# A depthwise convolution's taps dealt anew: half a tap per tile, three taps in the first 18 tiles, on TensorE

### What does this kernel compute?

```python
x = x + L0(group_norm(x))                      # bilinear shift, then a 1x1 convolution
h = concat(haar_dwt(group_norm(x)))            # 512 channels of 128x128
h = gelu(batchnorm(conv1x1(h, w_c1, b_c1)))    # 128 channels
res = h
o = dwconv3x3(h, dw_w, dw_b)                   # nine taps per channel, zero padding
o = layernorm_chw(o, gn_g, gn_b)               # over a whole image
o = conv1x1(gelu(conv1x1(o, pw1_w, pw1_b)), pw2_w, pw2_b)
h = o + res
h = gelu(batchnorm(conv1x1(h, w_c2, b_c2)))    # 512 channels
return x + haar_idwt(h)
```

### What does the change do?

The PSUM pair of a tile gets its taps from ScalarE, then TensorE, then VectorE. TensorE multiplies h, shifted by the tap, with a diagonal matrix of the tap's weights. From tile 18 on it does the lower-numbered half (4 of 8 rows) of tap (0, 1), and VectorE the other half; in tiles 0 to 17 it does the taps (0, 0), (0, 1) and (0, 2) whole, so that VectorE has three taps and GpSimd two. In those tiles three pairs of banks take turns, the third being the pair of the old tiles' convolutions, and the first old tile waits for tile 17. GpSimd's sum has two buffers. In ScalarE's list the product for GpSimd is made one step later, ahead of the old tile's Gelu, and the square of a finished tile one step later, behind it.

```diff
...
@@ -24,8 +25,12 @@
 NT = HH // TROWS
 ACT_TAP = (1, 1)
 POOL_TAPS = [(1, 0), (1, 2), (0, 0)]
-DVE_TAPS = [(0, 1), (0, 2), (2, 0), (2, 1), (2, 2)]
+PE_TAP = (0, 1)
+PE_ROWS = TROWS // 2
+DVE_TAPS = [(0, 2), (0, 1), (2, 0), (2, 1), (2, 2)]
 EARLY = 3
+HEAD = 18
+HEAD_PE_TAPS = [(0, 0), (0, 1), (0, 2)]
 TILES = B * NT
 RING = 20
 OLD_LAG = RING - 1
...
@@ -135,7 +141,8 @@
         a_buf = cut(TILE)
         hT_buf = [cut(4 * (P + 1)).rearrange("p (k c) -> p k c", k=4) for _ in range(2)]
         o_squares = cut(TILE // 2).bitcast(BF16)
-        pool_a, pool_b, pool_sum = (cut(TILE) for _ in range(3))
+        pool_a, pool_b = (cut(TILE) for _ in range(2))
+        pool_sum = [cut(TILE) for _ in range(2)]
 
         at[0] = 0
         h2_in = [cut(TILE) for _ in range(2)]
@@ -157,9 +164,17 @@
 
         ps_gram = ps[:, 3, 0:P + 1]
 
+        def dw_base(t):
+
+            return (4, 6, 0)[t % 3] if t < HEAD else 4 + 2 * (t % 2)
+
+        def dw_before(t):
+
+            return next((k for k in range(t - 1, -1, -1) if dw_base(k) == dw_base(t)), None)
+
         def dw(t):
 
-            return ps[:, 4 + 2 * (t % 2):6 + 2 * (t % 2), :].rearrange("p a (r c) -> p (a r) c", c=HW)
+            return ps[:, dw_base(t):dw_base(t) + 2, :].rearrange("p a (r c) -> p (a r) c", c=HW)
 
         def flat(block):
             return block.rearrange("p r c -> p (r c)")
@@ -175,19 +190,44 @@
 
             return TROWS - 1 if dy == 2 and t % NT == NT - 1 else TROWS
 
-        def h_tile(t, dy=1, dx=1):
+        def h_tile(t, dy=1, dx=1, first=0, last=TROWS):
 
             r = 1 + t % RING * TROWS + dy - 1
-            return h_rows[:, r + top(t, dy):r + end(t, dy), dx:dx + HW]
+            return h_rows[:, r + max(first, top(t, dy)):r + min(last, end(t, dy)), dx:dx + HW]
+
+        def pe_taps(t):
+
+            return [(tap, half) for tap in HEAD_PE_TAPS for half in range(2)] if t < HEAD else [(PE_TAP, 0)]
+
+        def pool_taps(t):
+            return POOL_TAPS[:2] if t < HEAD else POOL_TAPS
+
+        def pool_ops(t):
+
+            return 2 * len(pool_taps(t)) - 2
+
+        def pool_done(t):
+
+            return sum(pool_ops(k) for k in range(t + 1))
+
+        def dve_taps(t):
+
+            if t < HEAD:
+                return [(tap, 0) for tap in DVE_TAPS if tap not in HEAD_PE_TAPS]
+            return [(tap, PE_ROWS if tap == PE_TAP else 0) for tap in DVE_TAPS]
+
+        def early(t):
+            return 2 if t < HEAD else EARLY
 
         def tap_weight(dy, dx):
             return taps[:, 3 * dy + dx:3 * dy + dx + 1]
 
         def tap_order(s):
 
-            late = [(s - 2, i) for i in range(EARLY, len(DVE_TAPS) + 1)]
-            early = [(s - 1, i) for i in range(EARLY)]
-            return [(t, i) for pair in zip(late, early) for t, i in pair if 0 <= t < TILES]
+            late = [(s - 2, i) for i in range(early(s - 2), len(dve_taps(s - 2)) + 1)]
+            soon = [(s - 1, i) for i in range(early(s - 1))]
+            pairs = itertools.zip_longest(late, soon)
+            return [op for pair in pairs for op in pair if op and 0 <= op[0] < TILES]
 
         TAP_COUNT = {}
         for s_ in range(TILES + 2):
...
@@ -414,23 +454,24 @@
                                    ALU.mult, ALU.add).then_inc(pool_step, 1)
 
             for t in range(TILES):
-                n = t * POOL_OPS
+                n = pool_done(t - 1)
                 pool.wait_ge(h_ready, nth(t))
                 if t:
                     pool.wait_ge(pool_step, n)
                 pool_tap(pool_a, t, POOL_TAPS[0])
                 pool.wait_ge(product_made, t + 1)
 
-                if t:
-                    pool.wait_ge(dw_acc, o_made(t - 1))
+                if t >= 2:
+                    pool.wait_ge(dw_acc, o_made(t - 2))
                 pool.wait_ge(pool_step, n + 1)
-                pool.tensor_tensor(pool_sum, pool_a, pool_b, ALU.add).then_inc(pool_step, 1)
-                pool.wait_ge(pool_step, n + 2)
-                pool_tap(pool_a, t, POOL_TAPS[2])
-                pool.wait_ge(pool_step, n + 3)
-                first, last = top(t, POOL_TAPS[2][0]) * HW, end(t, POOL_TAPS[2][0]) * HW
-                pool.tensor_tensor(pool_sum[:, first:last], pool_sum[:, first:last], pool_a[:, first:last],
-                                   ALU.add).then_inc(pool_step, 1)
+                pool.tensor_tensor(pool_sum[t % 2], pool_a, pool_b, ALU.add).then_inc(pool_step, 1)
+                if len(pool_taps(t)) > 2:
+                    pool.wait_ge(pool_step, n + 2)
+                    pool_tap(pool_a, t, POOL_TAPS[2])
+                    pool.wait_ge(pool_step, n + 3)
+                    first, last = top(t, POOL_TAPS[2][0]) * HW, end(t, POOL_TAPS[2][0]) * HW
+                    total = pool_sum[t % 2][:, first:last]
+                    pool.tensor_tensor(total, total, pool_a[:, first:last], ALU.add).then_inc(pool_step, 1)
 
             def store_image(b, n):
                 with pool.Fori(0, NG) as g:
@@ -630,15 +671,18 @@
             def put_tap(t):
 
                 act.wait_ge(h_ready, nth(t))
-                if t >= 2:
-                    act.wait_ge(dw_acc, o_made(t - 2))
+                if t == 0:
+
+                    act.wait_ge(primed, 2)
+                if dw_before(t) is not None:
+                    act.wait_ge(dw_acc, o_made(dw_before(t)))
                 nc.scalar.activation(dw(t), h_tile(t, *ACT_TAP), ACT.Copy,
                                      scale=tap_weight(*ACT_TAP)).then_inc(dw_put, 1)
 
             def make_product(t):
 
                 if t:
-                    act.wait_ge(pool_step, (t - 1) * POOL_OPS + 2)
+                    act.wait_ge(pool_step, pool_done(t - 2) + 2)
                 nc.scalar.activation(rows(pool_b), h_tile(t, *POOL_TAPS[1]), ACT.Copy,
                                      scale=tap_weight(*POOL_TAPS[1])).then_inc(product_made, 1)
 
@@ -662,8 +706,12 @@
                 q = s - OLD_LAG
                 if s < TILES:
                     make_h(s)
+                if 0 <= s - 1 < TILES:
+                    make_product(s - 1)
                 if 0 <= q < TILES:
                     make_a(q)
+                if 0 <= s - 3 < TILES and (s - 3) % NT != NT - 1:
+                    square_o(s - 3)
                 if q >= 1:
                     copy_hT(q - 1, 0)
                 b = norm_step(s)
@@ -674,9 +722,7 @@
                     put_tap(s)
                 if q >= 1:
                     copy_hT(q - 1, 1)
-                if s < TILES:
-                    make_product(s)
-                if 0 <= s - 2 < TILES:
+                if 0 <= s - 2 < TILES and (s - 2) % NT == NT - 1:
                     square_o(s - 2)
 
             act.wait_ge(var_ready, 3 * B + 2)
@@ -813,9 +859,11 @@
 
                 if q % NT == 0:
                     pe.wait_ge(w_ready, q // NT + 1)
-                if q == TAIL + 1:
+                if q == 0:
+                    pe.wait_ge(dw_acc, o_made(HEAD - 1))
+                elif q == TAIL + 1:
                     pe.wait_ge(dw_acc, o_made(TILES - 1))
-                elif q:
+                else:
 
                     pe.wait_ge(h2_ready, nth(q - 2 if q > TAIL else q - 1))
                 for half in range(2):
@@ -860,7 +908,20 @@
                 pe.wait_ge(counter, n)
                 mm(out, weights[:, :], vec, start=False, stop=True, skip_group_check=True).then_inc(made, 1)
 
+            def add_pe_taps(t):
+
+                pe.wait_ge(dw_put, nth(t))
+                for tap, half in pe_taps(t):
+                    rows_ = h_tile(t, *tap, 4 * half, 4 * half + 4)
+                    first = max(0, top(t, tap[0]) - 4 * half) * HW
+                    last = mm(ps[:, dw_base(t) + half, first:], tap_diag[:, HEAD_PE_TAPS.index(tap), :], rows_,
+                              start=False, stop=True, skip_group_check=True)
+                last.then_inc(pe_tapped, 1)
+
             pe.wait_ge(bn1_ready, 1)
+            for bank in (0, 1, 4, 5, 6, 7):
+                last = prime(bank)
+            last.then_inc(primed, 1)
             for s in range(TILES + OLD_LAG + 2):
                 q = s - OLD_LAG
                 b, after = norm_step(s), norm_step(s - 1)
@@ -885,6 +946,8 @@
                 if 1 <= q <= TILES:
                     turn_h2(q - 1, 1)
                     gram_half(q - 1, 0)
+                if s < TILES:
+                    add_pe_taps(s)
 
 
             pe.wait_ge(cov_ready, 1)
@@ -977,6 +1040,8 @@
             tt(c1H[:, 2, :], bands[:, 1, :], bands[:, 3, :], ALU.add)
             done(tt(c1H[:, 3, :], bands[:, 1, :], bands[:, 3, :], ALU.subtract))
             done(ts(c1H[:, :, :], c1H[:, :, :], 0.5, None, ALU.mult))
+            for n, tap in enumerate(HEAD_PE_TAPS):
+                ts(tap_diag[:, n, :], ident[:, :], tap_weight(*tap), None, ALU.mult)
             nc.vector.memset(gram[:, :], 0.0).then_inc(setup_done, 1)
             dve.wait_ge(setup_done, 1)
             SETUP_STEPS = 23
@@ -1227,26 +1292,26 @@
 
```

(26 more changed lines are left out.)

### What does the profiler show before the change?

One profiled execution on the slowest core, in us unless ns is written; L12 is line 12 of the kernel. 1 busy time (PEld: TensorE's weight loads), 2 busy tenths in 40 slices (PEclk: granted clock), 3 DMA queues, 4 the chain that ended last, 5 costly groups with the idle time before them and its releaser, 6 DMA issues.

```text
span 5567.3 us, 54045 instructions
## 1 busy us (share of the span) xinstructions
PE 4574.4 (82%) x12292; PEld 2104.5 (38%) x12292; DVE 4818.3 (87%) x4463; ACT 4172.1 (75%) x5706; POOL 1108.8 (20%) x779
## 2 busy tenths in 40 slices
PE   1889999999999999999961777777897777777775
PEld 0334444444444444444420444444553222222222
DVE  6999898988989889899739999999939888888887
ACT  4887777777777777777635777777749888888887
POOL 0000000000000000000028777777601111111111
PEclk6999999999999999999985999999999999999998
DMA  8999999999999999999972333333219999999999
GB/s 338 370 360 409 426 425 425 415 426 426 417 426 416 426 425 417 423 370 392 355 257 72 118 117 117 117 119 121 99 25 216 237 235 236 236 236 235 237 235 224
DMA packets 256299, 1610.74 MB, mean 289 GB/s; under 512 B 30256, under 2 KB 30640, under 8 KB 92336
## 3 DMA queue, kind: packets, MB, share of 16 engines
q1 hardware_dynamic: 164016, 1005.35, 45.5%
q0 software_dynamic: 36864, 268.45, 23.2%
q10 hardware_dynamic: 55296, 335.57, 14.4%
HBM read 946.55 MB, written 662.70 MB: 289 GB/s over the span
## 4 chain that ended last, share of the span: by engine, by line
PE 35%; DMA 23%; DVE 16%; POOL 12%; issue 7%; ACT 3%; DVEq 0%; POOLq 0%; ACTq 0%; SPq 0%
DMA out_x<-arena 18%; PE ps L753 13%; PE ps L741 11%; PE ps L736 10%; POOL arena L427 5%; POOL arena L432 5%; DMA arena<-in_x 4%; DVE arena L1249 2%; DVE arena L1112 2%; POOL arena L413 2%; ACT arena L698 2%; DVE arena L1098 2%; DVE arena L1362 2%; DVE arena L1127 1%; DVE ps L1238 1%
## 5 line engine op out<-in xcount | busy, mean ns | idle before, releaser
L909 PE MATMUL ps<-arena,c2T 128*128 128x512 f32 x2048 | 1023.3, 651 | 367.4 <-ACT arena L691 365.1
L741 PE MATMUL ps<-arena 128*128 128x512 f32 x2048 | 965.1, 595 | 24.9 <-DVE arena L1127 24.9
L753 PE MATMUL ps<-arena 128*128 128x512 f32 x2048 | 963.8, 614 | 15.8 <-DVE small L1076 13.8
L736 PE MATMUL ps<-arena 128*128 128x512 f32 x1920 | 913.2, 598 | 43.2 <-DVE arena L1047 22.8
L413 POOL TENSOR_SCALAR arena<-arena,taps 128x1024 f32<-128x1024 f32 (+1 forms) x256 | 285.6, 1116 | 2918.5 <-ACT arena L609 2887.1
L489 ACT ACTIVATE arena<-ps,small 128x1024 f32<-128x1024 f32 x512 | 568.0, 1109 | 321.6 <-PE ps L741 321.0
L1238 DVE SCALAR_TENSOR_TENSOR ps<-arena,taps,ps 128x1024 f32<-128x1024 f32 (+1 forms) x640 | 784.0, 1282 | 6.7 <-ACT ps L635 6.0
L691 ACT ACTIVATE arena<-ps,small 128x512 f32<-128x512 f32 x1024 | 713.7, 778 | 97.8 <-DVE arena L1354 89.8
L1098 DVE SCALAR_TENSOR_TENSOR arena<-arena,shift 128x2048 f32<-128x2048 f32 x256 | 601.6, 2350 | 200.9 <-DMA arena<-in_x 150.9
L909 PEld LDWEIGHTS ps<-arena,c2T 128*128 128x128 f32 x2048 | 401.4, 205 | 988.6 <-ACT arena L691 559.7
L467 ACT ACTIVATE ps<-arena 128x1024 f32<-128x1024 f32 x512 | 526.4, 1028 | 169.8 <-ACT arena L489 159.6
(11 more groups left out here) (164 smaller groups left out, 5249.0 us busy)
## 6 DMA issues: line engine op xcount, KB each, us to landing
arena<-in_x SPq DMA_DIRECT2D x400, 1024.0 KB, 16.1
out_x<-arena ACTq DMA_DIRECT2D x256, 1024.0 KB, 9.1
arena<-out_x SPq DMA_DIRECT2D x256, 1024.0 KB, 17.0
out_x<-arena POOLq DMA_DIRECT2D x256, 1024.0 KB, 17.0
arena<-in_x SPq DMA_DIRECT2D x112, 1152.0 KB, 15.5
y_dram<-arena ACTq DMA_DIRECT2D x128, 512.0 KB, 8.6
arena<-y_dram SPq DMA_DIRECT2D x128, 512.0 KB, 3.3
h_dram<-arena SPq DMA_DIRECT2D x112, 512.0 KB, 2.6
```

Source lines behind the costliest of these rows:

```text
L736: mm(ps[:, r, :], w_right[:, :], u_buf[k][:, 2 * r:2 * r + 2, 2:W + 2], start=False, stop=False, skip_group_check=True)
L741: last = mm(ps[:, r, :], w_center[:, :], v_buf[k][:, r * BANK:(r + 1) * BANK], start=False, stop=True, skip_group_check=True)
L753: last = mm(ps[:, 4 + s % 2, :], w_c1b[:, q, :], cells[:, q // 2, q % 2, :, :], start=(q == 0), stop=(q == 3))
L909: last = mm(ps[:, 4 * k + q, :], c2T[:, q, :], h2[:, k * HC:(k + 1) * HC], start=True, stop=True)
```

### How long did it take before?

| what | value |
| --- | --- |
| time, median of 3 runs | 5567.97 us (5566.92 to 5568.93) |
| profiled execution, its own time | 5569.18 us |
| its span in the trace | 5567.3 us |
| busy over the span | TensorE 82%, VectorE 87%, ScalarE 75%, GpSimd 20% |
| stretch 2950 to 3000 us (no old tiles yet) | VectorE busy 48.80 of 50.00 us, GpSimd 46.36, ScalarE 29.50, TensorE 0.00; granted TensorE clock 0.50 |
| stretch 3200 to 3500 us (new and old tiles) | VectorE busy 293.84 of 300.00 us, GpSimd 233.06, TensorE 227.83, ScalarE 224.28; granted clock 0.97 |
| stretch 4000 to 4150 us (old tiles alone) | TensorE busy 140.13 of 150.00 us, VectorE 45.68 |

### What did the forecast say?

The prediction took VectorE to pace plain tiles and TensorE, after the change, the first 18; savings of 50 + 29 us less 7 us of costs made 72 us, giving 5497 us, range 5465 to 5535.

### What happened to the run time?

New time over old: 0.9772, so faster.

The changed kernel takes 5440.49 us (median of 4 runs, 5440.09 to 5444.59), the kernel before beside it 5567.82 us (4 runs): a ratio of 0.9772, 95% interval 0.976 to 0.9784.

What follows compares the result with a forecast made beforehand.

Steps and rivals of the forecast that it cites:

- the sum: Whole kernel: 50 us from 110 later tiles plus 29 us from the first 18, less 7 us of costs: 72 us saved.
- Half a tap per tile: 110 plain tiles: half a tap leaves VectorE, the period falls from 8.29 to about 7.8 us, saving 50 us.
- It fits only if the 1.16 us wait goes: Plain tiles: TensorE's work with the added product makes 7.6 us without waits, so its wait for ScalarE's Gelu must go.
- The strongest case for a slower kernel: Plain tiles: Gelu wait stays, TensorE paces at 8.73 us, 48 us lost, 22 us gained: 5594 us; slower given 0.09.
- The first 18 tiles: Tiles 0 to 17: VectorE does four operations for six, TensorE paces at about 5.6 instead of 7.2 us, saving 29 us.
- The clock did rise: First 18 tiles: TensorE's low clock (first conv 1008 ns) should rise once TensorE works steadily; no separate size given.
- The costs: One bubble of about 4 us at the first old tile and a few us of priming: 7 us together.

### Why was the prediction wrong?

The kernel became 127 us faster (5440.5 us after 5567.8, ratio 0.9772), where 72 us were forecast and at most 103 allowed for. The main reason is a gain that the sum put at nothing: the layer norm, worked out once per image, became about 6 us shorter each time through ScalarE's new order and GpSimd's second sum buffer, 40 us in all. A chain of kernels prices the three gains. The kernel before with the new order and the second buffer alone took 5527.6 us, 40 us less; with the first 18 tiles changed as well and no half tap, 5494.8 us, 33 us less again; the half tap then brings 54 us. The forecasts were nothing, 29 - 7 = 22 us, and 50 us.

- **Half a tap per tile: right.** The forecast was about 50 us over 110 tiles, with VectorE still pacing. The period of a plain tile fell from 8.29 to 7.76 us, as VectorE's half tap is 747 ns long where a whole one is 1280 ns. With the whole tap given back to VectorE from tile 18 on, the kernel took 5494.8 us: the half tap is worth 54 us.
- **"It fits only if the 1.16 us wait goes", TensorE's wait for ScalarE's Gelu, which ScalarE's new order was to remove: the fit came true, the condition was wrong.** With ScalarE's old order in the changed kernel, plain tiles still took 7.76 us, and the wait was 0.23 us. With the new order and buffers in the kernel before, the wait for the Gelu went, but TensorE then waited 1.67 us for h2 in place of 0.51, and the period stayed 8.29 us: they only move the wait. TensorE waited because VectorE paced, and the half tap used up that room in either order; so the fit came true for another reason than the one given. The strongest case for a slower kernel, in which the wait stays and the period grows to 8.73 us, was no danger for the same reason.
- **The first 18 tiles: right in kind, too small in size.** 29 us were forecast, from 7.2 down to 5.6 us per tile with TensorE pacing. The tiles went from 7.49 to 5.15 us, which is 35.7 us in the 15 intervals of the first image alone. The 5.6 us counted about 0.95 us for each of six products, taken from half of a four-instruction group of 1.98 us; back to back, TensorE's instructions follow each other every 0.43 us, and the 12 of a tile take 5.15 us. The clock did rise, from 0.50 with TensorE idle to 1.00, as forecast; it did so during the priming products ahead of these tiles.
- **The costs: somewhat too small.** Against 7 us forecast stand 4.9 us until the first sum (priming six banks took 6.97 us) and 5.1 us at the first old tile (two intervals of 23.0 us together, 18.0 before), 10 us together. With them the first 18 tiles are still worth 33 us.
- **What the sum left out, and so the step that failed: the layer norms.** ScalarE's new order was counted only as what lets the half tap fit, and the second buffer not at all. In the kernel before, five small operations of VectorE in each norm ran beside GpSimd's and took 6.1 us together, one of them 2.22 us and another 1.03 us; with the order and the buffers in it they took 1.7 us, these two 0.16 us each. VectorE's wait for ScalarE's square fell from 2.1 to 0.4 us. Together that is 6.1 us of the 6.2 us by which each of the six later norms became shorter. From 3060 to 3800 us of the kernel before GpSimd's first addition waited 137 us in 82 waits for VectorE's sum, so that its work came right behind that sum; in the same stretch of the changed kernel it waited 30 us for VectorE and 48 us for ScalarE's product, 3.37 us of them in the norm at 3120 us, while VectorE does three of these operations.

The cause of this last part is shown from four sides. The order and the two buffers alone, in the kernel before, gave 40 us (5527.6 us): 37.5 us at the six later norms, with plain tiles at 8.29 us as before. The changed kernel with the old order took 5509.2 us, with one buffer 5515.0 us; in both some of the small operations were 2.1 to 2.4 us long again. And with GpSimd busy at the norms, in the changed kernel, on work whose result nothing reads, some of those operations grew to 0.7 us and the kernel to 5457.5 us, 17 us more, 14 of them at the six later norms.

The sizes do not add up independently: the second buffer is worth 75 us in the changed kernel, 38 of them at the six later norms and 30 in the first image. There, by the order of the waits, one buffer ties GpSimd, ScalarE, TensorE and VectorE into a ring, and the 15 intervals take 106.2 us for 76.6. The rows that gave the missing term were in the trace of the kernel before: a 128x1 operation of 2.22 us beside others of 0.16 us.

### What carries over to other kernels?

An operation that takes many times what its twin of the same shape takes was here the sign of another engine in the way: see what ran beside it, and where that ended. A wait on an engine that does not pace is room, not a delay to be added to new work; take the loop of the engine that paces, and ask of each other engine whether its work fits in. Where a change reorders a list or adds a buffer to make another step possible, give these a term of their own in the sum.

### What did the runs show of the hardware?

VectorE's operations with two inputs in SBUF did not end before GpSimd's running operation did: a 128x1 TENSOR_TENSOR took 2.22 us beside a GpSimd addition and 0.16 us alone. In the kernel before, from 2895 to 4000 us, 22 such operations started with 0.2 us or more of a GpSimd operation still to run, and all ended within 0.02 us of its end. The Trainium skill says why, on the page "SBUF — State Buffer", section "SBUF: two separate sides": VectorE and GpSimd share a pair of ports under an exclusive lock, which an operation holds to its end, and a VectorE operation with two SBUF inputs needs it against a GpSimd operation that reads SBUF. The trace agrees, to 0.02 us at the operation's end. VectorE's taps, whose second input is in PSUM, were not held up: 1.28 to 1.30 us with GpSimd at work beside them. Among the operations with one tensor input both were seen: a TENSOR_SCALAR of 128x128 took 1.12 us beside GpSimd and 0.29 us alone, while one of 128x1 took 0.15 us within a GpSimd operation of 1.12 us.
